# Attention steps in another order: logits, transposes and energies in turns, row statistics a step ahead

### Which function is being tuned?

```python
x = x + tanh(g_xattn) * cross_attention(layernorm(x), ctx, Wq, bq, Wk, bk)
#   energy = query @ key.T; softmax over rows; rows of x (512 x 512) times the attention
x = x + tanh(g_ffn) * moe(layernorm(x), Wg, W1, W2, W3, bias)
#   logits = x @ Wg.T; sigmoid; top 2 of 8 (scores with bias); weights normalised
#   out = sum over the two experts of W2 @ (silu(W1 @ x) * (W3 @ x)) * weight
```

### What does the change do?

The diff reorders the lists of the four engines within the attention steps. On TensorE the logits of batch b - 1 and the transposes of its normalised rows stand between the projections and energies of batch b + 1, the last tile's logits and the table matmuls stand inside the first `attend`, and in the last step the logits stand inside the second and the transposes inside the third. The logits of batches 0 to 2 get other PSUM banks, and the products of `attend` and the query and key of batch 1 change banks with them, with two waits on the exponentials. On VectorE `norm1` of batch b + 1 is moved to the end of the step before, or, for batch 3, to earlier places in step 2; the one-hots of batch 0 move from the end of step 1 into step 2; the choice stands between the first two residuals, and the positions and router weights of batch 1 stand ahead of the low halves. On ScalarE the shifts of the rows stand between the exponentials. On GpSimd the statistics' scales come ahead of the scaling of the probabilities.

```diff
@@ -221,14 +221,14 @@
         ps_t = [bank(f"ps_t{i}", [P, KN, P]) for i in range(2)]
         ps_a = [bank(f"ps_a{i}", [P, N]) for i in range(2)]
         ps_r = bank("ps_r", [P, 512])
-        ps_qk = [[ps_a[1], ps_a[0]] if b == 1 else [ps_e[2], ps_e[0]] for b in range(NB)]
+        ps_qk = [[ps_a[1], ps_e[0]] if b == 1 else [ps_e[2], ps_e[0]] for b in range(NB)]
         ps_energy = [ps_e[2], ps_e[0], ps_e[1], ps_e[2]]
-        ps_av = [ps_a[1], ps_a[0], ps_e[0], ps_e[1]]
+        ps_av = [ps_a[1], ps_e[0], ps_a[0], ps_e[1]]
         ps_av_last = [ps_a[1], ps_e[0], ps_e[1], ps_a[0]]
         ps_pT = [[ps_t[0][:], ps_t[1][:]] + [i[:].rearrange("p (t m) -> p t m", t=T) for i in two]
-                 for two in [(ps_e[0], ps_e[1])] + [(ps_a[0], ps_e[2])] * (NB - 1)]
+                 for two in [(ps_a[0], ps_e[1])] + [(ps_e[0], ps_e[2])] * (NB - 1)]
         ps_gt = ps_e[2][:, 0:F].rearrange("p (k m) -> p k m", k=KF)
-        ps_logit = ps_r[:, 0:T * E].rearrange("p (t e) -> p t e", e=E)
+        ps_logit = [bank[:, 0:T * E].rearrange("p (t e) -> p t e", e=E) for bank in (ps_a[0], ps_a[0], ps_e[2], ps_r)]
         ps_cum = ps_r[:, 64:64 + T * E].rearrange("p (t e) -> p t e", e=E)
         ps_table = ps_r[:, 128:256]
         ps_cnt = ps_r[:, 256:258]
@@ -678,49 +678,55 @@
                 residual(0, 2)
                 residual(0, 3)
                 norm2(0, 1)
+                for h in range(2):
+                    norm1(1, h)
 
             def step(b):
 
                 top(b + 1, 0)
+                top(b + 1, 1)
+                if b > 1:
+                    row_hots()
+                    col_hots(b - 2)
+                inverse(b + 1, 0)
+                top(b + 1, 2)
+                inverse(b + 1, 1)
+                inverse(b + 1, 2)
+                top(b + 1, 3)
                 if b > 1:
                     route_weights(b - 2)
-                top(b + 1, 1)
-                inverse(b + 1, 0)
-                top(b + 1, 2)
+                inverse(b + 1, 3)
+                residual(b, 0)
                 if b > 1:
                     add_table(b - 2)
-                inverse(b + 1, 1)
-                norm1(b, 0)
-                inverse(b + 1, 2)
-                top(b + 1, 3)
-                norm1(b, 1)
-                inverse(b + 1, 3)
-                if b == NB - 2:
                     norm1(b + 1, 0)
                 compare(b - 1)
                 choose(b - 1)
-                residual(b, 0)
                 residual(b, 1)
                 norm2(b, 0)
-                if b == NB - 2:
+                if b > 1:
                     norm1(b + 1, 1)
+                    positions(b - 1)
+                    route_weights(b - 1)
                 for j in range(KN):
                     probsT_low(b + 1, j)
                 residual(b, 2)
-                positions(b - 1)
+                if b == 1:
+                    positions(b - 1)
                 residual(b, 3)
-                row_hots()
-                col_hots(b - 1)
-                if b < NB - 2:
-                    norm2(b, 1)
+                if b > 1:
+                    row_hots()
+                    col_hots(b - 1)
+                norm2(b, 1)
+                if b == 1:
+                    for h in range(2):
+                        norm1(b + 1, h)
 
             def last_step(b):
-                route_weights(b - 2)
                 add_table(b - 2)
                 candidates(0)
+                select(0)
                 residual(b, 0, True)
-                select(0)
-                norm2(b - 1, 1)
                 take_blocks(0)
                 residual(b, 1, True)
                 residual(b, 2, True)
@@ -882,7 +888,7 @@
 
             def router_exp(b):
                 act.wait_ge(logits_done, T * (b + 1))
-                nc.scalar.activation(ez[:], ps_logit, ACT.Exp, scale=-1.0).then_inc(ez_ready, 1)
+                nc.scalar.activation(ez[:], ps_logit[b], ACT.Exp, scale=-1.0).then_inc(ez_ready, 1)
 
             def w13_high(k, h):
 
@@ -956,17 +962,17 @@
                 evacuate_xnT(b - 1, 0, 0)
                 evacuate_k(b + 1)
                 evacuate_xnT(b - 1, 1, 1)
-                exponentials(b + 1, 0)
                 normalise(b - 1, 2)
                 normalise(b - 1, 3)
+                exponentials(b + 1, 0)
+                evacuate_xnT(b - 1, 2, 0)
                 exponentials(b + 1, 1)
+                evacuate_xnT(b - 1, 3, 1)
+                shift_rows(b, 0)
                 exponentials(b + 1, 2)
-                evacuate_xnT(b - 1, 2, 0)
-                evacuate_xnT(b - 1, 3, 1)
+                shift_rows(b, 1)
                 exponentials(b + 1, 3)
                 router_exp(b - 1)
-                shift_rows(b, 0)
-                shift_rows(b, 1)
                 xT_high(b + 1, 0, False)
                 xT_high(b + 1, 1, False)
                 for j in range(KN):
@@ -1122,22 +1128,22 @@
                     xT_low(1, t)
 
             def step(b):
+                scales2(b - 1, 1)
+                scales1(b)
+                for i in range(T):
+                    normalise_probs(b + 1, i)
                 if b > 1:
                     store_weights(b - 2)
-                scales2(b - 1, 1)
-                normalise_probs(b + 1, 0)
-                normalise_probs(b + 1, 1)
-                scales1(b)
-                normalise_probs(b + 1, 2)
-                normalise_probs(b + 1, 3)
                 scales2(b, 0)
-                for t in range(T):
+                xT_low(b + 1, 0)
+                if b == NB - 2:
+                    scales1(b + 1)
+                for t in range(1, T):
                     xT_low(b + 1, t)
                 if b == NB - 2:
-                    scales1(b + 1)
+                    store_weights(b - 1)
 
             def last_step(b):
-                store_weights(b - 2)
                 scales2(b - 1, 1)
                 rows = rows_there(0)
                 pool.wait_ge(tp_done, KN * NB)
@@ -1263,7 +1269,7 @@
             def logits(b, t):
                 pe.wait_ge(xnT_ready, T * b + t + 1)
                 for k in range(KN):
-                    mm = nc.tensor.matmul(ps_logit[:, t, :], xnT[:, t % 2, k, :], wg_sb[:, k, :],
+                    mm = nc.tensor.matmul(ps_logit[b][:, t, :], xnT[:, t % 2, k, :], wg_sb[:, k, :],
                                           start=(k == 0), stop=(k == KN - 1))
                 mm.then_inc(logits_done, 1)
 
@@ -1297,13 +1303,15 @@
                 nc.tensor.matmul(ps_slot[:, lo:hi], table[:], sel[:, lo:hi], start=True, stop=True)
                 nc.tensor.matmul(ps_blk[:, lo:hi], col_code[:], sel[:, lo:hi], start=True, stop=True).then_inc(slots_done, 1)
 
-            def attend(b, t, last=False, under=None):
+            def attend(b, t, last=False, between=None):
 
                 pe.wait_ge(xT_hi_ready, T * b + t + 1)
                 if last:
                     pe.wait_ge(x2_ready, T * (b - 1) + min(t + 2, T))
-                elif t >= 2:
-                    pe.wait_ge(exp_done, T * (b + 1) + t)
+                elif t == 2 and b > 0:
+                    pe.wait_ge(ez_ready, b)
+                elif t > 0:
+                    pe.wait_ge(exp_done, T * (b + 1) + max(t, 2))
                 p_hi, p_lo = probsT_hi[b % 2], probsT_lo[b % 2]
                 for n, (x_part, p_part) in enumerate(((xT_hi, p_hi), (xT_lo, p_hi), (xT_hi, p_lo))):
                     if n == 1:
@@ -1315,8 +1323,8 @@
                             pe.wait_ge(pt_lo_ready, KN * b + k + 1)
                         mm = nc.tensor.matmul((ps_av_last if last else ps_av)[t][:], x_part[:, k, t * P:(t + 1) * P], p_part[:, k, :],
                                               start=(n == 0 and k == 0), stop=(n == 2 and k == KN - 1))
-                    if n == 1 and under:
-                        under(0)
+                    if between and n < 2:
+                        between(n)
                 mm.then_inc(av_done, 1)
 
             def turn(j, buf):
@@ -1343,47 +1351,54 @@
 
                 project(b + 1, 0)
                 transpose_xn(b - 1, 0, 0)
+                project(b + 1, 1)
                 pe.wait_ge(x2_ready, T * (b - 1) + 3)
-                project(b + 1, 1)
+                logits(b - 1, 0)
                 transpose_xn(b - 1, 1, 1)
-                for i in range(3):
-                    energies(b + 1, i)
-                if b > 1:
-                    fill_table(b - 2)
+                energies(b + 1, 0)
+                logits(b - 1, 1)
+                energies(b + 1, 1)
+                energies(b + 1, 2)
+                transpose_xn(b - 1, 2, 0)
                 energies(b + 1, 3)
-                pe.wait_ge(table_ready, b)
-                for t in range(2):
-                    logits(b - 1, t)
-                for t in range(2, T):
-                    transpose_xn(b - 1, t, t - 2)
-                for t in range(2, T):
-                    logits(b - 1, t)
-                attend(b, 1)
```

(32 more changed lines are left out.)

### What did one profiled run look like?

How to read it: one execution, slowest core, us unless ns; L and a number is a source line. 1 busy time by engine, 2 the same in 40 slices (tenths; PEclk the granted TensorE clock), 3 DMA queues, 4 the chain that set the end, 5 groups by cost and what they waited for, 6 DMA issues and landing times.

```text
span 343.7 us, 5435 instructions
## 1 busy us (share of the span) xinstructions
PE 327.5 (95%) x1579; PEld 239.6 (70%) x1579; DVE 192.4 (56%) x475; ACT 148.2 (43%) x262; POOL 167.6 (49%) x176
## 2 busy tenths in 40 slices
PE   8999999998999899999999998999999999999992
PEld 5458668757887845576767676787778778778761
DVE  2496468985998428847986738334334433432430
ACT  2648474535544344747635642223332322323320
POOL 2735714713494602551865763644553664454323
PEclk9999998996799879999999999999999999999999
DMA  7969799196913491663157376455656655654544
GB/s 198 390 228 433 248 334 416 52 302 212 416 72 105 103 326 62 151 105 59 36 117 127 63 131 118 75 112 89 124 100 122 100 96 115 114 95 103 92 62 61
DMA packets 22300, 53.82 MB, mean 157 GB/s; under 512 B 3872, under 2 KB 3904, under 8 KB 21248
## 3 DMA queue, kind: packets, MB, share of 16 engines
q0 software_dynamic: 8800, 20.64, 33.4%
q1 hardware_dynamic: 13472, 32.83, 26.6%
HBM read 33.74 MB, written 19.73 MB: 156 GB/s over the span
## 4 chain that ended last, share of the span: by engine, by line
PE 78%; DVE 12%; issue 3%; ACT 2%; DMA 2%; POOL 1%; POOLq 1%; DVEq 0%; SPq 0%; ACTq 0%
PE ps_e L1431 33%; PE ps_a L1458 7%; PE ps_a L1453 6%; PE ps_t L1326 5%; PE ps_a L1316 4%; PE ps_a L1461 4%; PE ps_r L1266 3%; PE ps_e L1316 3%; PE ps_e L1441 3%; PE ps_e L1244 3%; PE ps_e L1233 2%; PE ps_a L1463 2%; DVE split_ops L485 1%; DVE st L522 1%; DMA plain_ops<-ctx_cols 1%
## 5 line engine op out<-in xcount | busy, mean ns | idle before, releaser
L1174 POOL DMA_INDIRECT out<-plain_ops,slot_tok x39 | 65.7, 1685 | 78.6 <-ACT plain_ops L1019 38.5
L753 DVE SCALAR_TENSOR_TENSOR plain_ops<-plain_ops,probs_xg,ps_e 128x256 f32<-128x256 f32 x39 | 18.7, 480 | 85.0 <-ACT plain_ops L1013 83.2
L1158 POOL DMA_INDIRECT probs_xg<-xn_dram,slot_tok x39 | 45.3, 1161 | 21.1 <-issue 13.1
L1013 ACT ACTIVATE plain_ops<-ps_e 128x256 f32<-128x256 f32 x39 | 15.0, 384 | 81.9 <-PE ps_e L1431 81.9
L1019 ACT COPY plain_ops<-ps_a 128x512 f32<-128x512 f32 x39 | 22.9, 587 | 42.4 <-PE ps_a L1463 28.4
L1431 PE MATMUL ps_e<-split_ops 128*128 x136 | 38.6, 344 | 0.0
L1431 PE MATMUL ps_e<-w,split_ops 128*128 x128 | 35.7, 397 | 0.0
L1458 PE MATMUL ps_a<-w,plain_ops 128*128 x52 | 26.8, 596 | 2.1 <-DVE before L765 2.1
L1431 PEld LDWEIGHTS ps_e<-split_ops 128*128 128x128 f32 x136 | 25.6, 188 | 4.6 <-issue 1.9
L1431 PEld LDWEIGHTS ps_e<-w,split_ops 128*128 128x128 f32 x128 | 24.1, 188 | 5.7
L1431 PE MATMUL ps_e<-w,turned 128*128 x56 | 28.0, 633 | 0.0
(11 more groups left out here) (204 smaller groups left out, 661.7 us busy)
## 6 DMA issues: line engine op xcount, KB each, us to landing
w<-w SPq DMA_DIRECT2D x4, 2048.0 KB, 12.2
xT_sb<-x_cols SPq DMA_DIRECT2D x4, 1024.0 KB, 6.5
w<-w SPq DMA_DIRECT2D x4, 1024.0 KB, 7.9
w<-x_rows SPq DMA_DIRECT2D x4, 512.0 KB, 8.1
rows_sb<-x_rows SPq DMA_DIRECT2D x4, 512.0 KB, 8.8
out<-w SPq DMA_DIRECT2D x4, 512.0 KB, 5.4
xn_dram<-xn_even SPq DMA_DIRECT2D x4, 512.0 KB, 4.4
out<-rows_sb SPq DMA_DIRECT2D x4, 512.0 KB, 6.8
```

The source lines that it names most:

```text
L1158: nc.gpsimd.indirect_dma_start(xg[:, buf, :], None, xn_dram[0:rows, :], bass.IndirectOffsetOnAxis(ap=slot_tok[:, j:j + 1], axis=0)).then_i ...
L1174: nc.gpsimd.indirect_dma_start(out[0:rows, :], bass.IndirectOffsetOnAxis(ap=slot_tok[:, j:j + 1], axis=0), y_sb[:, par, :], None, compute_ ...
```

### What were the times without the change?

| what | value |
|---|---|
| median of 3 runs | 346.31 us (344.5 to 346.74) |
| the profiled execution | 345.52 us, its span 343.7 us |
| TensorE busy | 327.5 us (95%) |
| VectorE busy | 192.4 us (56%) |
| ScalarE busy | 148.2 us (43%) |
| GpSimd busy | 167.6 us (49%) |
| mean granted TensorE clock | 0.968 of full speed |
| TensorE's steps, by the timeline | step 1 starts at 38.7 us, step 2 at 67.1 us, the last step at 103.6 us, the first expert block at 119.9 us |

### Did it help?

New time over old: 0.9874, so faster.

| | before | changed |
|---|---|---|
| median | 345.97 us (344.5 to 346.74, 4 runs) | 341.44 us (341.42 to 341.76, 4 runs) |
| ratio | 1 | 0.9874, 95% interval 0.9846 to 0.9902 |
| the profiled execution | 345.52 us, span 343.7 us | 341.46 us, span 339.7 us |
| mean granted TensorE clock there | 0.968 | 0.987 |
| TensorE busy | 327.5 us | 321.8 us |

The change is 4.5 us (1.3%) faster. In the later comparisons of the experiments the kernel before had medians of 345.96 us (31 executions, 343.35 to 348.52), 346.28 and 346.18 us. Of the 31, the seven with a mean granted clock of 0.973 to 0.978 took 343.35 to 345.16 us, and the 24 with 0.959 to 0.968 took 345.42 us or more.

A forecast was written before the change was run, and what follows sets the result against it. TensorE was taken to set the order, held back by its clock in the attention steps, with VectorE limiting step 2. Terms 2.0 + 2.6 + 1.2 = 5.8 us, so 346.3 - 5.8 = 340.5 us, range 337 to 345.

The forecast's parts named there:

- Step 1, predicted to win 2.0 us: Attention step, 50 to 67 us: 1.7 us of clock and some waits, together 2.0 us after VectorE's batch 2 statistics.
- The clock part: Step 1, 50 to 67 us at a granted clock of 0.90: 1.7 us of clock to win.
- Step 2, predicted to win 2.6 us by filling VectorE's hole: Attention step from near 67 us: TensorE could win 5 us of clock, but VectorE limits; 2.6 us counted.
- VectorE's hole: Step 2, 76 to 85 us: VectorE's only real hole, 4.5 us, of which 2.6 us counted as filled.
- The statistics of batch 2, counted into the end of step 1: End of step 1: VectorE takes back time with these statistics (3 us), already allowed for in the 2.0 us.
- the prediction's case for a slower kernel: Step 2: new VectorE waits stop TensorE twice and its clock falls for longer, about 350 us; slower given 0.06.
- The last step, predicted to win 1.2 us: Last attention step: statistics (1.30 us) no longer between selection and block list, ahead of the first gather; 1.2 us more.
- The expert blocks stay: After the attention steps: the 220 us of expert blocks were claimed to stay unchanged.

### Why was the prediction right, and which of its steps were not?

The forecast was 340.5 us (337 to 345) and faster; the change brought 346.0 to 341.4 us. That the total came so near is luck in part: 2.6 us too much in one stage and 1.1 us in another met gains of 2.0 and 1.1 us that were not counted.

**The main cause of the measured gain is TensorE's clock.** The kernel before has its logits, 16 and 32 matmuls of 8 columns, and its transposes in one run; in or behind such a run the granted clock mostly fell from 2.4 to 1.2 GHz, for 4 to 11 us in its profiled execution. In its last step that run stands right ahead of the first expert block, where TensorE sets the time: from 112 to 126 us the clock was 0.76, and the block's first eight matmuls took 5.70 us, in the changed kernel 3.69. This is shown by the changed kernel with the old last step, which took 344.9 us: with eight unused 512-column matmuls put into the run it took 342.5 us, and the clock of the stretch went from 0.76 to 1.00. With TensorE's new order of the last step alone, the kernel before took 343.5 us. With its old order of steps 1 and 2 the changed kernel took 343.7 us against 341.4; of that, 1.35 us lie in step 1, where the clock fell to 0.94, and 0.8 us in step 2, where the mean clock was 0.91 in both. The Trainium skill, "TensorE: Matmul & The Clock Gate", section "What's actually happening", states that the default state is throttled and activity releases it, with 1.2 and 2.4 GHz as the two states. The trace agrees on the two states: in the kernel before, the clock reads 0.50 in each microsecond from 118 to 123 us and 1.00 ahead of 117 us. The fall came while TensorE issued its small matmuls with waits of 0.33 and 0.59 us.

The fall does not follow every time. In the profiled executions that have the runs it came in 3 of 5 in step 1, in 5 of 5 in step 2 and in 2 of 3 in the last step. Where the small matmuls stand between wide ones it came in none of 5 in step 1 and in 1 of 6 in the last step, there ahead of the first of them.

**Step 1, predicted to win 2.0 us, won 0.9** (28.4 to 27.5 us). The clock part was as forecast, 0.94 to 1.00, or 1.7 us, though in two kernels with the old order the clock of step 1 was 1.00 as well. The term was too large because it left out a wait that the change makes: the transposes of the probabilities need the second residual, which now stands behind the choice, and TensorE waited 1.24 us for it.

**Step 2, predicted to win 2.6 us by filling VectorE's hole, won nothing** (36.5 to 36.7 us; by its distance from the first energies, the end of the step came 0.8 us sooner). This is the step of the prediction that failed; the 2.6 us were an estimate that followed none of the work put into the hole to its end. The hole of 4.3 us shrank to 1.7, but the time went to other work and to other waits. VectorE was busy 33.1 us in the step in place of 30.8, as it now also carries the router weights of batch 1 (1.0 us) and the end of the positions of batch 0 (1.7 us). The statistics of batch 2, counted into the end of step 1, ran in step 2 as before, now from 71.1 to 74.2 us, ahead of its first row maximum. And three things hold each other up: the one-hots of batch 0 (3.6 us) stand ahead of the third row maximum; GpSimd works out the shifts at that moment; and ScalarE has the shifts ahead of its third exponential. In the changed kernel GpSimd's part of that reads

```profile
75.95 2.23 POOL L1106 TENSOR_SCALAR ln_scale<-rstd,gate 128x4 f32<-128x4 f32 x1 [0.18 <-POOL rstd L1105]
78.16 1.31 POOL L1107 TENSOR_SCALAR neg_scale<-rstd,gate 128x4 f32<-128x4 f32 x1
```

and in step 1, with no one-hots beside it, each took 0.28 us: 3.0 us of delay. The choice ended at 89.87 us, and the transposes of the probabilities wait for the residual behind it: TensorE waited 2.85 us and its clock fell to 0.58 from 90.6 to 98 us. That was the prediction's case for a slower kernel, and it came true in part: there was one long wait, but less clock was lost than before (a mean of 0.91 in the step against 0.86), and at the end of the step TensorE still waited 0.69 us for VectorE's one-hots. With 1.9 us of statistics taken off VectorE the end of the step came 0.8 us sooner and the kernel took 339.9 us. Other executions of the changed kernel show the same: with mean clocks from 0.987 to 0.993 the span was 339.6 to 340.0 us, and the one with 0.987 took 339.7.

**The last step, predicted to win 1.2 us, won 2.3**, 1.3 us of it clock. The reason given was half right. The block list was hardly sooner (110.72 against 110.86 us), as TensorE now has logits ahead of the list's matmuls and VectorE waits 0.68 us for them; with the statistics moved and TensorE's order left as it was, the list came 4.6 us after the table matmuls in place of 5.5. But GpSimd had the scales of batch 2 behind it when the list came, and issued the first gather at 112.09 in place of 113.83 us. With these statistics put back alone the kernel took 342.4 us, so that the move is worth about 1.0 us.

**The first block's 2.0 us were in no term.** The prediction read the clock of steps 1 and 2 and never that of 112 to 126 us, where TensorE sets the time and a low clock goes straight into it. "The expert blocks stay" was right for the other 217 us and wrong for the first 7.

What stays open: the new last step on the old steps 1 and 2 took 342.9 us in its best execution and 347.8 us in the median. The profiled one, of 347.9 us, lost the clock at its head, from 108 to 118 us; that the six others above 347 us did the same is likely from their mean clock (0.950 to 0.962), but not shown. With TensorE's part of it alone the clock did not fall there, though the wait before the table matmuls was as long (1.5 us in both), nor with VectorE's and GpSimd's part of it alone, at a wait of 2.6 us. Which executions lose the clock isn't explained by these runs.

### What carries over to other kernels?

Multiply each stretch's length by one less its granted clock, and ask of each product whether TensorE sets the end of that stretch; only there it is time. A long run of matmuls of few columns and of transposes is busy in the profile and can still cost the clock of what follows, in some executions and not in others, so that one profile is no proof of its absence: put such matmuls singly between wide ones, above all ahead of a stretch that TensorE bounds. Before a hole in an engine's list is counted as a gain, follow what fills it to the next wait, and look at what runs on the engine beside it.

### What did the runs show of the hardware?

VectorE and GpSimd stretch each other. GpSimd operations on 128x4 elements took 2.23 and 1.31 us beside VectorE's 128x1024 one-hots and 0.28 us without them; a one-hot took 2.33 us beside GpSimd's split of the rows, and 1.22 us alone. The Trainium skill, "SBUF — State Buffer", section "SBUF: two separate sides", says that the two share a port pair under an exclusive lock, taken by VectorE operations in a 2-port mode or with two SBUF inputs against a GpSimd operation that reads SBUF, and held for the whole instruction. The trace agrees in that the small operations ended about when a one-hot ended (78.18 and 79.5 us against 78.1 and 79.4).

Unused work made a kernel faster: with eight more 512-column matmuls in its run of small ones, the changed kernel with the old last step took 342.5 us in place of 344.9, at a clock of 1.00 in place of 0.76 around them.

The times of one and the same kernel went with its clock: among 31 executions of the kernel before, those with a mean clock of 0.973 or more took 343.35 to 345.16 us, the others 345.42 to 348.52 us.
